# Local attention layers: a step's values multiplied at the head of the next tick, right before that tick's scores

### What does this kernel compute?

```python
for l in range(2):
    q, k, v = split(shift_token(x) @ wqkv[l], 3)          # 8 heads of 64
    q, k = rotary_xpos(l2norm(q) * qs, l2norm(k) * ksc)
    o = local_attention(q, k, v)     # windows of 128; each looks at its own and the one before
    x = x + o @ wo[l]
    h = layernorm(shift_token(x)) @ w1[l] + b1[l]
    a, g = split(h, 2)
    x = x + (a * gelu(g)) @ w2[l] + b2[l]
```

### What does the change do?

In TensorE's program the call of `values` for a step moves from between two full-array products of a tick to the head of the next tick, directly ahead of that tick's `scores`; for the last tick of a slot that is the head of the next slot. Nothing else moves, and no other engine's program changes.

```diff
+                    if is_step(g - 2):
+                        values(g - 2)
                     if is_step(g):
                         scores(g)
...
                         project(nxt, 0, 1)
-                    if is_step(g - 1):
-                        values(g - 1)
...
                         project(nxt, 0, 2)
 
+                    if is_step(g - 1):
+                        values(g - 1)
                     if is_step(g + 1):
                         scores(g + 1)
...
                         output(old)
-                    if is_step(g):
-                        values(g)
...
                         project(nxt, 1, 1)
 
+                    if is_step(g):
+                        values(g)
                     if is_step(g + 2):
                         scores(g + 2)
...
                         project(nxt, 1, 2)
-                    if is_step(g + 1):
-                        values(g + 1)
                     if front:
                         turn_heads(nxt, 0, g + 2)
...
                         feed(older)
 
+                    if is_step(g + 1):
+                        values(g + 1)
                     if is_step(g + 3):
                         scores(g + 3)
...
                         hidden(old, 0)
-                    if is_step(g + 2):
-                        values(g + 2)
                     if tail:
                         pe.wait_ge(rstd_done.sem, rstd_done.at(old, 1))
                         hidden(old, 1)
```

### What did one profiled run look like?

How to read it: one execution, slowest core, us unless ns; L and a number is a source line. 1 busy time by engine, 2 the same in 40 slices (tenths; PEclk the granted TensorE clock), 3 DMA queues, 4 the chain that set the end, 5 groups by cost and what they waited for, 6 DMA issues and landing times.

```text
span 1337.1 us, 21796 instructions
## 1 busy us (share of the span) xinstructions
PE 1217.1 (91%) x7266; PEld 858.5 (64%) x7266; DVE 581.8 (44%) x1460; ACT 636.7 (48%) x1597; POOL 377.3 (28%) x410
## 2 busy tenths in 40 slices
PE   7997899999758999858899999999999999999887
PEld 3554788988635666633567666676667667666666
DVE  1223521010026677635554555455554554555432
ACT  3332353434216566533465555555555555555432
POOL 2000400000064242224533433244333432343200
PEclk9998899999959999988999999999999999999999
DMA  5030649999440000000000000010010000000000
GB/s 172 16 106 0 238 161 319 319 330 324 156 164 10 17 2 2 2 19 1 1 1 1 1 1 1 1 48 1 17 43 22 1 9 1 9 9 9 8 2 24
DMA packets 57804, 85.80 MB, mean 64 GB/s; under 512 B 7484, under 2 KB 45712, under 8 KB 57712
## 3 DMA queue, kind: packets, MB, share of 16 engines
q1 hardware_dynamic: 55072, 77.41, 17.2%
q0 software_dynamic: 2640, 7.21, 1.5%
HBM read 74.38 MB, written 10.22 MB: 63 GB/s over the span
## 4 chain that ended last, share of the span: by engine, by line
PE 40%; issue 10%; POOL 3%; ACT 1%; DVE 1%; POOLq 0%; ACTq 0%; DVEq 0%; PEldq 0%
PE l_bank L1573 9%; PE l_bank L1633 9%; PE l_bank L1643 7%; PE l_bank L1594 3%; PE l_ps_o L1554 3%; PE l_ps_s L1527 3%; PE l_ps_t L1541 3%; PE l_ps_t L1586 2%; POOL l_R L1913 2%; POOL l_prob L1904 1%; PE l_bank L1618 1%; PE l_bank L1612 1%; ACT l_prob L1764 1%; POOL l_R L1926 0%; ACT l_probT L1771 0%
## 5 line engine op out<-in xcount | busy, mean ns | idle before, releaser
L1904 POOL TENSOR_TENSOR l_prob<-l_prob,l_rsum 128x768 f32<-128x768 f32 x64 | 94.0, 1470 | 410.6 <-DVE l_rsum L1990 410.6
L1573 PE MATMUL l_bank<-wqkv,l_hT 128*128 128x512 f32 x384 | 190.3, 622 | 4.1 <-ACT l_hT L1751 4.1
L1633 PE MATMUL l_bank<-l_centred,w 128*128 128x256 f32 (+1 forms) x704 | 161.1, 382 | 1.4 <-ACT l_centred L1817 1.4
L1764 ACT ACTIVATE l_prob<-l_prob,l_peak 128x128 f32<-128x128 f32 (+1 forms) x256 | 114.1, 448 | 73.0 <-DVE l_peak L1983 72.9
L1633 PEld LDWEIGHTS l_bank<-l_centred,w 128*128 128x128 f32 (+1 forms) x704 | 129.0, 188 | 21.2 <-issue 4.5
L1983 DVE CUSTOM_DVE_ANT_0 l_prob<-l_ps_s,l_mask 128x128 f32<-128x128 f32 (+1 forms) x256 | 75.9, 351 | 97.3 <-PE l_ps_s L1527 97.3
L1573 PEld LDWEIGHTS l_bank<-wqkv,l_hT 128*128 128x128 f32 x384 | 68.7, 195 | 71.6 <-issue 70.9
L1271 DVE TENSOR_REDUCE h_spaced<-h_ps_s 128x2 f32<-128x512 f32 x128 | 79.5, 685 | 40.3 <-PE h_ps_s L1005 40.3
L1643 PE MATMUL l_bank<-l_hid,w 128*128 128x256 f32 (+1 forms) x384 | 95.7, 394 | 0.7 <-DVE l_hid L2037 0.7
L1913 POOL TENSOR_TENSOR l_R<-l_AB 128x256 f32<-128x256 f32 x128 | 89.4, 724 | 11.4 <-DVE l_AB L2003 11.4
L643 PE MATMUL m_ps_h<-m_xt,m_w 128*128 128x128 f32 x736 | 87.3, 277 | 5.4 <-ACT m_hid L714 3.4
(11 more groups left out here) (204 smaller groups left out, 2011.1 us busy)
## 6 DMA issues: line engine op xcount, KB each, us to landing
m_w<-W SPq DMA_DIRECT2D x46, 1024.0 KB, 7.6
wqkv<-F_wqkv SPq DMA_DIRECT2D x2, 1536.0 KB, 6.7
sorted_x<-a_zeros SPq DMA_DIRECT2D x1, 2944.0 KB, 11.9
m_b<-b SPq DMA_DIRECT2D x23, 128.0 KB, 8.4
m_xr<-sorted_x SPq DMA_DIRECT2D x23, 128.0 KB, 5.8
sorted_y<-m_y POOLq DMA_DIRECT2D x23, 128.0 KB, 6.1
w<-F_w SPq DMA_DIRECT2D x2, 1386.0 KB, 8.8
a_ctx<-ctxT SPq DMA_DIRECT2D x4, 512.0 KB, 4.4
```

Of the source, the lines that this page charges most:

```text
L1573: mm = nc.tensor.matmul(ps("qkv"[n] + str(t), unit)[:], hT[:, c, t * P:(t + 1) * P], wqkv[:, c, n * INNER:(n + 1) * INNER], start=(c == 0) ...
L1633: mm = nc.tensor.matmul(to[0:m, n * S:(n + 1) * S], w1[:, c, start:start + m], centred[:, c, :], start=(c == 0), stop=(c == C - 1))
L1764: op = nc.scalar.activation(part, part, ACT.Exp, scale=-1.0, bias=peak[g % 2][:, e, w:w + 1], accum_out=sums[g % 2][:, e, w:w + 1])
L1904: nc.gpsimd.tensor_tensor(blocks, blocks, spread(rsum[g % 2][:, :, 1:4], P, 3), ALU.mult).then_inc(prob_done.sem, 1)
```

### How fast was the old version?

| | |
|---|---|
| time, median of 3 runs | 1338.06 us (1337.71 to 1338.64) |
| profiled execution | 1338.91 us, its span 1337.1 us |
| TensorE busy | 1217.1 us (91% of the span) |
| ScalarE busy | 636.7 us (48%) |
| VectorE busy | 581.8 us (44%) |
| GpSimd busy | 377.3 us (28%) |

### What was predicted before the run?

TensorE was taken to set the pace in the local layers. From 1338 us, 12 us saved at boundaries, less about 1.5 us for a dearer boundary and growing waits, gave 1327.5 us, range 1321 to 1336 us.

### Faster or slower?

Change in run time: -1.2%.

| | before | after |
|---|---|---|
| median | 1337.88 us (4 runs, 1336.07 to 1338.64) | 1321.39 us (4 runs, 1319.93 to 1324.03) |
| profiled execution, its span | 1338.91 us, 1337.1 us | 1324.03 us, 1322.2 us |
| TensorE busy | 1217.1 us | 1209.5 us |

The ratio is 0.9882 with a 95% interval of 0.9867 to 0.9897: 13.8 to 17.8 us less, 16.5 us between the medians. The forecast was 1327.5 us.

What follows compares the result with a forecast made beforehand.

Steps and rivals of the forecast that it cites:

- the open step of the forecast: At the new boundary from values to scores: it costs no more than the entry already contained in the scores' 0.86 us.
- The forecast's way to be slower: Going from values to scores could drain the array, say 0.1 us net per step, about 1344 us; chance of slower 0.06.
- The term that was too large: In each step, one exit fewer from values to full-array work saves 0.19 us: 64 x 0.19 = 12 us.
- The term with the wrong sign: TensorE's waits: about 1.5 us taken off for a slightly dearer boundary and waits growing as TensorE reaches consumers sooner.

### Why was the prediction right, and where its sum was not?

**The cause.** The main cause is that TensorE crosses fewer boundaries, that is, changes between products on half of the array and products on all of it. The change takes each step's values from between two full-array products and puts them directly ahead of the scores. In a plain unit, in which TensorE never waits, two projections that stood around values then take 3.43 us in place of 1.72 + 1.91 us. That it is the boundary was tried with an extra full-array product in the changed kernel. Put between values and scores it took 0.42 us, and the kernel 1345.05 us; put ahead of the values it took 0.22 us, and the kernel 1334.11 us. The boundary is what costs, not the place of the values. A second cause, which the forecast did not see, is shorter waits: by the lists of waits 6.6 us, against about 8.6 us of boundaries (estimates below).

The Trainium skill's page "TensorEngine Tiling (Array Packing)", section "Key Properties", says that changing the tiling mode drains TensorE. The traces agree that leaving the values costs time, 0.20 us, and do not show whether a drain is what takes it.

**That scores cost the same behind values as behind the full array** was the open step of the forecast, and it held: 0.85 to 0.86 us both ways. The forecast's way to be slower, a drain between values (half of the columns) and scores (half of the rows) that outweighs the gain, does not show as anything beyond that.

**The term that was too large: 64 boundaries of 0.19 us, 12 us.** A plain unit shrank by 0.54 us, not by four times 0.19 us; taken for all 16 units, which is an estimate, that is 8.6 us. Two of a unit's four ticks gain 0.19 to 0.20 us each. The third gains 0.14 us, since there the values stood ahead of transposes (1.02 us, now 0.88 us), not of a projection. The last gains nothing: 0.19 us saved in the hidden layer is lost at its head, where the feed's last product, on 42 rows, used to lie between the first scores. With the scores put first in that tick alone, feed and scores took 6.43 us again in place of 6.63 us, and a unit 42.25 in place of 42.45 us. The forecast counted the boundaries that go and took every tick for alike; it did not look at what the values would now stand behind.

**The term with the wrong sign: waits.** The forecast called TensorE's waits in the stage a few microseconds and took off about 1.5 us for a dearer boundary and for waits that grow. The listed waits of the kernel before sum to 16.2 us from 690 to 1330 us, and to 28.8 us over the whole stage. Some waits did grow, but the sum shrank, from 28.8 to 22.2 us. In four units of the second layer the values stood ahead of the transposes of a finished unit, and VectorE had to take these out before it inverted the sums for the next probabilities; TensorE then waited 1.06 us per unit for those, and now waits 0.26 us, 3.2 us together. With only these transposes moved ahead of the values in the kernel before, which keeps the number of boundaries, the kernel took 1332.94 us against 1337.72 us. The wait for probabilities had been in sight as 6.7 us, the largest sum of that list; the forecast used it to show that the stage is bound by TensorE and did not ask what led up to it.

**The two together.** 8.6 us of boundaries and 6.6 us of waits make 15.2 us; the profiled executions lie 14.9 us apart, the medians 16.5 us. By units, the two traces give 4.9 us in the nine plain units, 5.2 us in the four with a finished unit, 3.0 us in the first two and 1.8 us at the end, 14.9 us in all. The measured 1321.39 us lie just inside the lower end of the range, 1321 us. That the sum came so near is in part luck, because one term was too large and another, of about the same weight, was missing; with the boundaries alone the time would have been about 1329 us, an estimate (1337.9 - 8.6). The rest of the waits is read from the two traces and was not tried by a run of its own. In the first two units of the stage it is about 2 us: the waits for copies of the probabilities fell from 5.1 to 0.4 us there, while those for l_R, which the transposes of the next heads need, grew from 3.7 to 6.2 us. At the end of the stage it is about 1.4 us.

### What carries over to other kernels?

Where TensorE sets the pace, count the changes between full-array, row-half and column-half products in its program, and put partial products of either kind next to each other: leaving the values for a full-array product cost 0.20 us here (0.14 us into transposes), a quarter of the 0.80 us of the values themselves. Look at both neighbours of the place a group moves to, not only of the one it leaves: here the new place parted two partial products once per unit, and gave one saving back. A wait in the list of waits is worth tracing back through the other engines' program order: work that needs no early place may stand in front of something that does.

### What was not expected of the hardware?

The last product of the feed, on 42 rows, and the first scores, on 64 rows, lie among each other in the records and cost no boundary (6.43 us together, 6.63 us with values between them). Leaving that 42-row product for the full array cost as much as leaving the column halves: 0.42 us for a product that takes 0.22 us behind full-array work. Going from column halves straight to row halves, 0.85 to 0.86 us for the scores, cost no more than coming from the full array. Behind values the weight load of a full-array product started only with the product, where behind a projection it started 0.42 us ahead of it.
